# Edges spread over 128 partitions, and the second experts' first layer computed transposed

**Profiler page.** The page is one execution under the profiler, slowest core; times in us unless marked ns, Lnnn a source line. Parts: engine busy times, 40 slices in busy tenths (PEclk is TensorE's granted clock), DMA queues, the critical chain, the costliest instruction groups (busy, mean ns, idle before and its releaser), DMA issues. The chain is left out here.

```text
span 2755.6 us, 37141 instructions
## 1 busy us (share of the span) xinstructions
PE 2072.6 (75%) x10427; PEld 1575.3 (57%) x10428; DVE 1073.9 (39%) x2122; ACT 660.9 (24%) x2059; POOL 1328.0 (48%) x1253
## 2 busy tenths in 40 slices
PE   0277688500199999999548999994999789999991
PEld 0153377400176666666447999994456667777771
DVE  8711311000176666666764222221765521111113
ACT  0020133200022222222321333331544112222220
POOL 0877777777677777777601333332312012222220
PEclk9985599855599999999857999997999589999996
DMA  6121111111222222222332111112600400011015
GB/s 209 22 33 20 21 24 23 23 19 23 54 47 53 47 53 54 46 53 46 15 113 91 34 38 34 38 34 77 210 21 0 128 23 30 30 33 32 30 29 145
DMA packets 166961, 141.73 MB, mean 51 GB/s; under 512 B 87112, under 2 KB 142517, under 8 KB 166787
## 3 DMA queue, kind: packets, MB, share of 16 engines
q1 hardware_dynamic: 121963, 84.69, 11.0%
q0 software_dynamic: 38432, 52.44, 9.6%
q10 hardware_dynamic: 6520, 4.05, 0.5%
HBM read 100.61 MB, written 40.01 MB: 51 GB/s over the span
## 5 line engine op out<-in xcount | busy, mean ns | idle before, releaser
L441 POOL DMA_INDIRECT slots<-A_pay,A_ids x425 | 517.2, 1217 | 153.2 <-issue 144.6
L777 POOL DMA_INDIRECT D_hg<-table,D_pay x440 | 468.8, 1066 | 139.5 <-issue 133.5
L1330 POOL DMA_INDIRECT ys<-E_y,M_place x112 | 126.9, 1133 | 613.3 <-DVE E_y L1530 355.4
L861 PE MATMUL bank<-D_val,D_hot 128*125 128x325 f32 x880 | 282.0, 444 | 2.1 <-DVE D_val L812 2.1
L1486 PE MATMUL bank<-W_w_in,E_xT 128*128 x896 | 269.1, 453 | 0.1
L822 DVE TENSOR_TENSOR G_agg<-G_agg,bank 125x325 f32 x440 | 215.9, 491 | 53.4 <-DVE G_agg L822 20.5
L1376 PEld LDWEIGHTS bank<-E_xT,E_w 128*128 128x128 f32 x1792 | 211.3, 194 | 2.8
L1486 PEld LDWEIGHTS bank<-W_w_in,E_xT 128*128 128x128 f32 x896 | 166.8, 191 | 78.1 <-issue 2.6
L1376 PE MATMUL bank<-E_xT,E_w 128*128 128x128 f32 x1792 | 211.4, 277 | 0.0
L1322 POOL DMA_INDIRECT E_xt<-xn_rows,M_token x112 | 123.2, 1100 | 181.3 <-SPq L107 145.3
L1389 PE MATMUL bank<-M_w_out,E_hT 128*128 x896 | 202.8, 380 | 0.8 <-DVE E_y L1411 0.8
(11 more groups left out here) (329 smaller groups left out, 3198.6 us busy)
## 6 DMA issues: line engine op xcount, KB each, us to landing
W_w_in<-in_L_ffn_w_T SPq DMA_DIRECT2D x32, 341.0 KB
W_w_in<-in_L_ffn_W_T SPq DMA_DIRECT2D x16, 512.0 KB
M_w_out<-in_L_ffn_W_T SPq DMA_DIRECT2D x8, 1024.0 KB
slots<-A_fill SPq DMA_DIRECT2D x8, 935.0 KB, 11.5
D_pay<-slots SPq DMA_DIRECT2D x110, 68.0 KB, 1.9
D_hg<-table,D_pay POOLq DMA_INDIRECT x440
slots<-A_pay,A_ids POOLq DMA_INDIRECT x425
A_pay<-in_edge_attr SPq DMA_DIRECT2D x17, 390.6 KB
```

Source lines behind the costliest of these rows:

```text
L441: gp.indirect_dma_start(g["slots"], bass.IndirectOffsetOnAxis(ap=ids[:, b, u:u + 1], axis=0), pay[:, b, u, :], None).then_inc(s_scat[b], 16)
L777: gp.indirect_dma_start(hg[:, b, j, :], None, g["table"], bass.IndirectOffsetOnAxis(ap=pay[:, b, j, AT + 1:PAY].bitcast(I32), axis=0)).the ...
L861: pe.matmul(bank[4 + j][0:P, 0:VW], hot[:, b % VR, j, :], val[:, b % VR, j, :], start=True, stop=True).then_inc(s_main, 1)
L1330: gp.indirect_dma_start(g["ys"], bass.IndirectOffsetOnAxis(ap=place[:, t:t + 1], axis=0), y[:, t % 2, :], None).then_inc(s_st[t % 2], 16)
```

**Starting point.**

| what | value |
|---|---|
| time, median of three runs | 2751.93 us (2751.85 to 2754.9) |
| the profiled execution, its own time | 2757.35 us |
| its span in the profile | 2755.6 us |
| TensorE, matmuls busy | 2072.6 us (75%) |
| VectorE busy | 1073.9 us (39%) |
| ScalarE busy | 660.9 us (24%) |
| GpSimd busy | 1328.0 us (48%) |
| mean granted TensorE clock | 0.867 |

**Reference program.**

```python
edge_index = jnp.stack([src, dst])
xn = _layernorm(x, axis=-1)
x = x + _L0_gnn_ref(xn, ..., edge_index) + _L0_mix_ref(xn[None], ...)[0]
x = x + _L0_ffn_ref(_layernorm(x, axis=-1)[None], ...)[0]
xn = _layernorm(x, axis=-1)
x = x + _L1_gnn_ref(xn, edge_index, edge_attr_32, ...) + _L1_mix_ref(xn[None], ...)[0]
x = x + _L1_ffn_ref(_layernorm(x, axis=-1)[None], ...)[0]

# in the graph networks, with src = edge_index[0]
heads = [jax.ops.segment_sum(w[:, hd:hd + 1] * x[dst], src, num_segments=N) for hd in range(H)]
sums = jax.ops.segment_sum(time_feat, src, num_segments=n)

# _L1_ffn_ref: 8 experts, the best 2 for each node; C = 256, H = 682
h1 = jnp.einsum('nc,ehc->neh', flat, w1)
h3 = jnp.einsum('nc,ehc->neh', flat, w3)
h = jax.nn.silu(h1) * h3
y = jnp.einsum('neh,ech->nec', h, w2)
out = jnp.einsum('ne,nec->nc', gates, y)
```

**Change tried.** The edges lie on 128 partitions with 415 on each; the five that are left over form a column of their own with 5 rows. A scatter writes 128 rows, and there are 416 of them instead of 425. The buffers and the binning by VectorE go from 125 to 128 partitions, and from 425 to 416 columns. In the second experts, the hidden layer is computed transposed: VectorE copies the tile's weights to one of two fixed places, TensorE multiplies with blocks of 128 x 128 of them standing and the 128 rows streaming, in 22 products for each tile (ten blocks and one that holds the last 42 columns of both matrices, over two halves of the depth). ScalarE writes Silu of the one half, and VectorE's gate multiplies in the other, right into the layout that the second layer reads; for that the two matrices lie in the other order. The transposes of the gate's result and their copies are gone.

In the diff, the same replacement of `P` by `EP` in the buffers and in the binning is left out.

```diff
 E = 53125
-EC = E // P
+EP = 128
+EM = E // EP
+ER = E - EM * EP
+EC = EM + 1
...
+HF = (H1C - 1) * 128
+HR = H1 - HF
+HP = 64
...
-    attr = a["edge_attr_32"].rearrange("(p c) f -> p c f", c=EC)
+    attr = a["edge_attr_32"][0:EP * EM, :].rearrange("(p c) f -> p c f", c=EM)
+    attr_rest = a["edge_attr_32"][EP * EM:E, :]
...
-    ROUNDS = EC // EU
+    ROUNDS = EM // EU + 1
+    LAST = EM - (ROUNDS - 1) * EU
...
-            sp.dma_start(src_i[:, :], a["src"].rearrange("(p c) -> p c", c=EC)).then_inc(s_edges, 16)
-            sp.dma_start(dst_i[:, :], a["dst"].rearrange("(p c) -> p c", c=EC)).then_inc(s_edges, 16)
+            for ends_of, name in ((src_i, "src"), (dst_i, "dst")):
+                sp.dma_start(ends_of[:, 0:EM], a[name][0:EP * EM].rearrange("(p c) -> p c", c=EM)).then_inc(s_edges, 16)
+            sp.wait_ge(s_none, 2)
+            for ends_of, name in ((src_i, "src"), (dst_i, "dst")):
+                sp.dma_start(ends_of[0:ER, EM:EC], a[name][EP * EM:E].unsqueeze(1)).then_inc(s_edges, 16)
...
             def load(n, r, b):
                 wait_count(sp, s_scat[b], r * (16 * EU))
-                sp.dma_start(pay[:, b, :, 0:AT], attr[:, bass.ds(n * EU, EU), :]).then_inc(s_attr[b], 16)
+                if isinstance(n, int) and n == ROUNDS - 1:
+                    sp.dma_start(pay[:, b, 0:LAST, 0:AT], attr[:, n * EU:EM, :]).then_inc(s_attr[b], 16)
+                    sp.dma_start(pay[0:ER, b, LAST, 0:AT], attr_rest).then_inc(s_attr[b], 16)
+                else:
+                    sp.dma_start(pay[:, b, :, 0:AT], attr[:, bass.ds(n * EU, EU), :]).then_inc(s_attr[b], 16)
             over_rounds(sp, load, ROUNDS // 2, 2, ROUNDS % 2)
...
                 wait_count(gp, s_scat[b], r * (16 * EU))
-                gp.tensor_copy(pay[:, b, :, AT:PAY].bitcast(I32), ends[:, bass.ds(n * EU, EU), :]).then_inc(s_ends, 1)
-                gp.tensor_copy(ids[:, b, :], row_i[:, bass.ds(n * EU, EU)]).then_inc(s_ends, 1)
+                ending = isinstance(n, int) and n == ROUNDS - 1
+                w = LAST + 1 if ending else EU
+                gp.tensor_copy(pay[:, b, 0:w, AT:PAY].bitcast(I32), ends[:, bass.ds(n * EU, w), :]).then_inc(s_ends, 1)
+                gp.tensor_copy(ids[:, b, 0:w], row_i[:, bass.ds(n * EU, w)]).then_inc(s_ends, 1)
                 gp.wait_ge(s_ends, n * 2 + 2)
-                gp.wait_ge(s_attr[b], r * 16 + 16)
+                gp.wait_ge(s_attr[b], r * 16 + (32 if ending else 16))
                 gp.sem_inc(s_go, 1)
-                for u in range(EU):
-                    gp.indirect_dma_start(g["slots"], bass.IndirectOffsetOnAxis(ap=ids[:, b, u:u + 1], axis=0),
-                                          pay[:, b, u, :], None).then_inc(s_scat[b], 16)
+                for u in range(w):
+                    lanes = ER if ending and u == LAST else EP
+                    gp.indirect_dma_start(g["slots"], bass.IndirectOffsetOnAxis(ap=ids[0:lanes, b, u:u + 1], axis=0),
+                                          pay[0:lanes, b, u, :], None).then_inc(s_scat[b], 16)
             over_rounds(gp, scatter, ROUNDS // 2, 2, ROUNDS % 2)
-            gp.wait_ge(s_scat[0], (ROUNDS // 2 + 1) * 16 * EU)
+            gp.wait_ge(s_scat[0], ROUNDS // 2 * 16 * EU + 16 * (LAST + 1))
             gp.wait_ge(s_scat[1], ROUNDS // 2 * 16 * EU)
...
-            v.wait_ge(s_edges, 32)
+            v.memset(src_i[:, EM:EC], N).then_inc(s_none, 1)
+            v.memset(dst_i[:, EM:EC], 0).then_inc(s_none, 1)
+            v.wait_ge(s_edges, 64)
...
-    for name, c, width in ((("L0_ffn_W1_T", 0, H0),) if layer == 0 else (("L1_ffn_w1_T", 0, H1), ("L1_ffn_w3_T", H1, H1))):
+    for name, c, width in ((("L0_ffn_W1_T", 0, H0),) if layer == 0 else (("L1_ffn_w3_T", 0, H1), ("L1_ffn_w1_T", H1, H1))):
...
-    HB = bank[0:4]
     HC = H1C
-    tb, xb, yb = [bank[4], bank[5]], bank[7], bank[6]
-    half = H1 // 2
-    chunks = [(c * 128, min(128, H1 - c * 128)) for c in range(HC)]
+    hb = [bank[0:3], bank[3:6]]
+    xb, yb = bank[7], bank[6]
+    both = w_in["t"][:, :, :].rearrange("p n (h f) -> p n h f", f=H1)
     with Stage(nc, "E1") as st:
         xt = st.sb("xt", [SLOT, 2, D])
         xT = st.sb("xT", [128, 2, KC, SLOT])
-        h = st.sb("h", [SLOT, H1])
+        w13 = st.sb("w13", [128, 2, KC, 2, HF])
+        w13r = st.sb("w13r", [128, 2, KC, 2, HP])
         hT = st.sb("hT", [128, 2, HC, SLOT])
         y = st.sb("y", [SLOT, 2, D])
         s_x, s_st = st.sems("x"), st.sems("stored")
-        s_tr, s_xT, s_h, s_hs, s_hd, s_hTp, s_hT, s_y, s_ys = (st.sem(n) for n in (
-            "x_transposed", "xT", "h", "h_gate", "h_sb", "h_transposed", "hT", "y", "y_sb"))
+        s_tr, s_xT, s_pads, s_w13, s_h, s_silu, s_hT, s_y, s_ys = (st.sem(n) for n in (
+            "x_transposed", "xT", "pads", "w13", "h", "silu", "hT", "y", "y_sb"))
         block = st.block()
 
         @block.gpsimd
...
                 mm.then_inc(s_tr, 1)
 
             def hidden(t, b):
-                e = pe.value_load(tile_map[0:1, bass.ds(t, 1)], min_val=0, max_val=NE - 1)
+                wait_count(pe, s_hT, t - 1)
+                pe.wait_ge(s_w13, t + 1)
                 pe.wait_ge(s_xT, t + 1)
-                for n in range(4):
-                    for c in range(KC):
-                        mm = pe.matmul(HB[n][:, 0:half], xT[:, b, c, :],
-                                       w_in["t"][:, bass.ds(e * KC + c, 1), n * half:(n + 1) * half].rearrange("p o f -> p (o f)"),
-                                       start=c == 0, stop=c == 1)
+                for m in range(HC - 1):
+                    for part in range(2):
+                        out = hb[b][part][:, m * 128:m * 128 + SLOT] if m < 4 else hb[b][2][:, part * 128:part * 128 + SLOT]
+                        for c in range(KC):
+                            pe.matmul(out, w13[:, b, c, part, m * 128:(m + 1) * 128], xT[:, b, c, :], start=c == 0, stop=c == 1)
+                for c in range(KC):
+                    mm = pe.matmul(hb[b][2][:, 256:256 + SLOT], w13r[:, b, c, :, :].rearrange("p h f -> p (h f)"), xT[:, b, c, :], start=c == 0, stop=c == 1)
                 mm.then_inc(s_h, 1)
 
             def tile(t, b):
-                pe.wait_ge(s_hd, t + 1)
-                wait_count(pe, s_hT, t)
-                for n, (c0, w) in enumerate(chunks):
-                    mm = pe.transpose(tb[n // 4][0:w, n % 4 * 128:n % 4 * 128 + SLOT], h[:, c0:c0 + w], g["ident"][:, :])
-                mm.then_inc(s_hTp, 1)
+                if inside(t + 1, FT):
+                    hidden(t + 1, 1 - b)
                 if inside(t + 2, FT):
                     turn(t + 2, b)
-                if inside(t + 1, FT):
-                    hidden(t + 1, 1 - b)
                 e = pe.value_load(tile_map[0:1, bass.ds(t, 1)], min_val=0, max_val=NE - 1)
                 wait_count(pe, s_ys, t)
                 pe.wait_ge(s_hT, t + 1)
-                for n, (c0, w) in enumerate(chunks):
+                for n in range(HC):
+                    w = 128 if n < HC - 1 else HR
                     mm = pe.matmul(yb[:, 0:D], hT[0:w, b, n, :], w_out["t"][0:w, bass.ds(e, 1), n, :].rearrange("p o f -> p (o f)"),
                                    start=n == 0, stop=n == HC - 1)
                 mm.then_inc(s_y, 1)
             turn(0, 0)
             turn(1, 1)
-            pe.wait_ge(w_in["sem"], 16 * w_in["loads"])
             hidden(0, 0)
             pe.wait_ge(w_out["sem"], 16 * w_out["loads"])
             over_tiles(pe, tile, FT, 4)
 
         @block.vector
         def _(v):
-            def gate(t):
-                wait_count(v, s_hTp, t)
-                v.wait_ge(s_hs, t + 1)
-                for n in range(2):
-                    cols = slice(n * half, (n + 1) * half)
-                    o = v.tensor_tensor(h[:, cols], h[:, cols], HB[2 + n][:, 0:half], ALU.mult)
-                o.then_inc(s_hd, 1)
+            def fix_weights(t, b):
+                e = v.value_load(tile_map[0:1, bass.ds(t, 1)], min_val=0, max_val=NE - 1)
+                wait_count(v, s_h, t - 1)
+                v.tensor_copy(w13[:, b, :, :, :], both[:, bass.ds(e * KC, KC), :, 0:HF])
+                v.tensor_copy(w13r[:, b, :, :, 0:HR], both[:, bass.ds(e * KC, KC), :, HF:H1]).then_inc(s_w13, 1)
+
+            def gate(t, b):
+                v.wait_ge(s_silu, t + 1)
+                v.tensor_tensor(hT[:, b, 0:4, :].rearrange("p c q -> p (c q)"), hT[:, b, 0:4, :].rearrange("p c q -> p (c q)"),
+                                hb[b][0][:, :], ALU.mult)
+                v.tensor_tensor(hT[:, b, 4, :], hT[:, b, 4, :], hb[b][2][:, 0:SLOT], ALU.mult)
+                v.tensor_tensor(hT[0:HR, b, 5, :], hT[0:HR, b, 5, :], hb[b][2][0:HR, 256:256 + SLOT], ALU.mult).then_inc(s_hT, 1)
 
             def tile(t, b):
+                if inside(t + 2, FT):
+                    fix_weights(t + 2, b)
                 if inside(t + 1, FT):
-                    gate(t + 1)
+                    gate(t + 1, 1 - b)
```

(80 more changed lines are left out.)

**Outcome.** Change in run time: -5.0%.

The changed kernel takes 2615.66 us (median of four runs, 2611.51 to 2620.32) where the kernel before takes 2753.41 us in the same comparison: 138 us less, a ratio of 0.9497 with a 95% interval of 0.9473 to 0.9521. The forecast was 2613 us.

A forecast was written before the change was run, and what follows sets the result against it. The prediction took GpSimd's scatters to bound the front and TensorE the second experts. From 2752 us it took 97 us for the scatters and 42 us for the second experts: 2613 us, 2590 to 2695 in 8 of 10 cases.

The forecast's parts named there:

- What bounds the front: Front, 68.1 to 730.3 us: GpSimd's scatters of the edges end it; TensorE has little left, 23 us between 500 and 720.
- the price of a scatter: Front: a scatter of 128 rows takes 0.95 to 1.0 us, where one of 125 rows takes 1187 ns.
- The size of the front's term: Front: 416 scatters need about 565 us instead of 662, 97 us less.
- the scaling by columns from the first experts: Second experts' first-layer products: the first experts' 401 us times 4352/4096 gives 426 us, 42 us less than 468.
- the weight copies fit behind TensorE: Second experts: VectorE's copies of weights ahead fit behind a full TensorE, as in the first experts; no time added.
- The forecast of a slower end: Whole kernel: scatters keep their price and the experts' steps run in series, about 10 us a tile: 2840 us; slower 0.03.

**Why the prediction was right, and where two of its terms were not.**

The total was right, 2613 us against 2615.66, but that it came so close is luck, as two errors cancel: the edges gave 121 us where 97 were forecast, and the second experts 16 us where 42 were.

**What bounds the front: right.** The prediction said that GpSimd's chain of scatters ends the front and that TensorE has little left there, so time off the scatters moves all that follows. With the scatters from 61.8 to 614.0 us instead of 68.1 to 730.3, the first gather of the next stage came 118 us earlier, and with the new edge layout alone the whole kernel took 2631.47 us instead of 2752.86.

**The main cause, the price of a scatter: right, but without the rule behind it.** The forecast was that 128 rows would cost 0.95 to 1.0 us, because the row count was the plainest difference from the gathers of 128 rows, which took 944 ns. They cost 958 ns, where 125 rows cost 1187 ns. With the new layout kept and each scatter cut to 125 rows, the price went back to 1187 ns and the kernel to 2715.37 us: the row count alone is worth 100 us, the largest part of the measured gain. What makes 128 rows cheap is how evenly they divide. The recorded DMA packets show that a scatter goes out in equal shares, the largest number up to 16 that divides its rows: 128 rows in 16 shares of 8, 125 in 5 shares of 25, 127 in one of 127. In a kernel whose scatters wrote other counts, the price lay within 42 ns of a straight line through the rows of a share (13.5 ns each), and didn't follow the number of rows: 126 rows cost 995 ns, 112 cost 953, 64 cost 910, and 127 cost 2568.

**The size of the front's term: too small by 24 us.** The prediction gave 565 us to 416 scatters, 1.36 us each; they took 552 us, 1.33 us each, because the price landed at the low end of its range. And it left out the start: the edges' numbers arrived earlier (VectorE's first operation on them began at 4.1 us instead of 7.2), and the first scatter began 6.3 us earlier. From the last scatter to the first gather it was 1.7 us less. These are 21 of the 24 us; the other 3 are within the spread of the runs.

**The second experts: the step that failed is the scaling by columns from the first experts.** The prediction took 401 us of the first experts' first-layer products, times 4352/4096 streamed columns, for 426 us. The products took 449 us, first start to last, because the first experts' pace doesn't hold for a layer that ends in a partial piece. The second layer's last product has 42 rows of 128, and the weight load ahead of it and the one behind it each wait 0.33 us. These idle times were in the kernel before too; the prediction read TensorE's busy share, which showed no gap, where the row of the weight loads showed the idle time. With that piece filled up with zeros to 128 rows, one tile went from 8.03 to 7.64 us, which is 7.19 us of the first experts times 4352/4096, and the kernel from 2615.66 to 2594.33 us. The 0.39 us of 56 tiles are 22 of the 23 us that the products took beyond the forecast. The scaling holds for whole pieces, and the partial one had to be added to it.

The Trainium skill's page TensorEngine Tiling (Array Packing), Key Properties, says that a change of the tiling mode drains TensorE. Two waits of 0.33 us around the 42-row piece, and none when it has 128 rows, would fit that, but no row here shows that the 42-row product is such a change.

**That the weight copies fit behind TensorE: right.** VectorE's share in the second experts rose from 16% to 40% and a scatter of GpSimd there from 987 to 1406 ns on average, but with the last piece filled up a tile takes 7.64 us, the pace of its columns, so neither costs time that shows there.

**The forecast of a slower end: didn't come.** About 2840 us (its terms add up to 2830) needed scatters that keep their price and experts that run in series at about 10 us a tile; the scatters took 958 ns and a tile 8.03 us.

**What to carry to other kernels.**

For an indirect DMA that GpSimd issues again and again, choose the row count by its divisors: in the scatters here 128, 112 or 64 rows cost 0.91 to 0.96 us, 125 cost 1.19 and 127 cost 2.57. An odd remainder is better put into one small transfer of its own; the one of 5 rows here cost 0.87 us. Gathers and rows of other sizes were not tried. When a stage is sized by the streamed columns of another, look for pieces that use part of the array: one 42-row product among 28 cost 0.39 us a tile, and zeros up to 128 rows took that back. A busy share of 100% on TensorE didn't show this; the idle time of the weight loads did.

**What was not expected of the hardware.**

A scatter of 127 rows takes 2568 ns of GpSimd's time, 2.7 times that of one with 128; its rows went as one share of 127, where 128 rows went as 16 shares of 8. A product with 42 of 128 rows makes its own weight load and the next one each wait 0.33 us, although it streams no more columns than a full one. And the loads of the edges' numbers had landed 3.1 us earlier with 128 partitions of 415 entries than with 125 of 425, although two small loads for the remaining edges were added; why is not shown.
